# The last stage of a graph network with expert layers: expert number read from the gate rows, the step reordered, the third bias on GpSimd

**Profiler page.** The page is one execution under the profiler, slowest core; times in us unless marked ns, Lnnn a source line. Parts: engine busy times, 40 slices in busy tenths (PEclk is TensorE's granted clock), DMA queues, the critical chain, the costliest instruction groups (busy, mean ns, idle before and its releaser), DMA issues. The chain is left out here.

```text
span 1569.0 us, 29251 instructions
## 1 busy us (share of the span) xinstructions
PE 1325.6 (84%) x7700; PEld 1120.1 (71%) x7701; DVE 754.3 (48%) x2063; ACT 575.5 (37%) x1193; POOL 642.1 (41%) x791
## 2 busy tenths in 40 slices
PE   6999787399998999999999999977767777667773
PEld 5888676288887888888888888865555555555651
DVE  2657744644343444444454444445454554545642
ACT  4877555133232333333323333343432333323330
POOL 2542266647777734412221240014444544545221
PEclk9999888599999999999999999998988889888996
DMA  8465254346667556424433441115455544555335
GB/s 251 136 186 166 88 176 157 127 135 214 203 211 214 189 173 180 134 94 134 136 90 97 130 120 53 47 36 143 125 149 162 169 140 124 154 166 161 110 97 144
DMA packets 182621, 224.46 MB, mean 143 GB/s; under 512 B 33584, under 2 KB 155312, under 8 KB 182576
## 3 DMA queue, kind: packets, MB, share of 16 engines
q1 hardware_dynamic: 140080, 121.16, 25.0%
q0 software_dynamic: 42496, 102.79, 22.5%
HBM read 159.40 MB, written 64.49 MB: 143 GB/s over the span
## 5 line engine op out<-in xcount | busy, mean ns | idle before, releaser
L938 ACT ACTIVATE hsT_hi<-bank 128x512 fp32r<-128x512 f32 x142 | 85.0, 598 | 398.7 <-PE bank L1216 398.7
L1359 PE MATMUL bank<-work 128*64 128x256 f32 x512 | 90.5, 516 | 123.8 <-DMA work<-in_we 123.8
L1702 DVE TENSOR_TENSOR work<-bank,work 128x512 f32<-128x512 f32 x142 | 98.3, 692 | 198.7 <-ACT work L933 99.7
L1192 PE MATMUL bank<-w_hi,xsT_hi 128*128 x568 | 191.7, 419 | 0.0
L1192 PE MATMUL bank<-w_lo,xsT_hi 128*128 x568 | 179.6, 398 | 0.0
L1192 PE MATMUL bank<-w_hi,xsT_lo 128*128 x568 | 176.7, 392 | 0.0
L1359 PEld LDWEIGHTS bank<-work 128*64 128x64 f32 x512 | 45.3, 182 | 158.7 <-issue 114.1
L581 POOL TENSOR_TENSOR ve<-mv,cst 128x4 f32<-128x4 f32 x64 | 13.1, 205 | 349.3 <-DVE mv L1413 348.7
L611 POOL DMA_INDIRECT xs_dram<-xg,slot_now x128 | 126.5, 988 | 51.7 <-issue 33.0
L1695 DVE TENSOR_TENSOR hsT_lo<-bank,hsT_hi 128x512 fp32r<-128x512 f32 x142 | 98.3, 692 | 102.0 <-ACT hsT_hi L938 102.0
L736 POOL DMA_INDIRECT work<-ys_dram,slot_now x128 | 125.5, 980 | 47.4 <-issue 34.1
(11 more groups left out here) (174 smaller groups left out, 2712.0 us busy)
## 6 DMA issues: line engine op xcount, KB each, us to landing
work<-in_we SPq DMA_DIRECT2D x128, 256.0 KB, 4.4
work<-in_w POOLq DMA_DIRECT2D x48, 512.0 KB, 5.6
w_hi<-in_w POOLq DMA_DIRECT2D x48, 512.0 KB, 6.1
work<-xs_dram SPq DMA_DIRECT2D x142, 128.0 KB, 2.1
ys_dram<-work SPq DMA_DIRECT2D x142, 128.0 KB
work<-in_x SPq DMA_DIRECT2D x16, 512.0 KB, 3.8
x_dram<-work SPq DMA_DIRECT2D x16, 512.0 KB, 3.1
n_dram<-work SPq DMA_DIRECT2D x16, 512.0 KB, 3.3
```

Source lines behind the costliest of these rows:

```text
L938: act.activation(hsT_hi[:, i.slot], bank[0][:, :], ACT.Copy).then_inc(hsT_hi_ready, 1)
L1192: mm = pe.matmul(to, a[:, k * P:(k + 1) * P], w[:, ds(w_columns + k * n, n)], start=(a is hi and w is w_hi and k == 0), stop=(a is lo and ...
L1359: mm = pe.matmul(bank[6 + pair][half, j * D:(j + 1) * D], n3T[:, 2 * pair + j, k, half], wsel[:, 2 * pair + j, b, k], start=(k == 0), stop ...
L1702: dve.tensor_tensor(h_sb[:, i.slot], bank[4 + i.slot][:, :], g_sb[:, i.slot], ALU.mult).then_inc(h_done, 1)
```

**Timings so far.**

- time, median of 3: 1569.66 us (1568.11 to 1570.8)
- profiled execution: 1570.75 us, span 1569.0 us
- PE busy: 1325.6 us (84%)
- DVE busy: 754.3 us (48%)
- ACT busy: 575.5 us (37%)
- POOL busy: 642.1 us (41%)
- mean granted TensorE clock: 0.918
- graph experts (L1359) on PE: first at 1082.9 us, last at 1563.6 us

**Task.**

```python
x = x + L0_gnn(layernorm(x), adj, ...)        # attention over 128 graphs of 64 nodes, D = 256
x = x + L0_ffn(layernorm(x), ...)             # top 2 of 8 experts for each token
# the last stage of the kernel:
n = layernorm(x)
h = relu(adj @ (n @ W1) + b1)
h = relu(adj @ (h @ W2) + b2)
x = x + adj @ (h @ W3) + b3
n = layernorm(x)
scores = softmax(mean(n, axis=1) @ Wg + bg)   # one row of 16 for each graph
idx = argmax(scores)
gate = scores[idx]
x = x + gate * (n @ We[idx] + be[idx])        # one of 16 experts for each graph
```

**Change tried.** SyncE reads the expert numbers from `picked`, one row for each graph, which VectorE writes within the gate chain; the cast after the spread stays for the bias gather. The loads of a pair of tiles wait for the experts of that pair alone. TensorE computes the first aggregation of group g+1 within step g, before the spread and the third aggregation; the two halves of the graph experts come behind the first layer and behind the second support; the logits come between the halves of the third support, which now has banks 2 and 3. VectorE's and ScalarE's orders follow. The third bias is added to `x2` on GpSimd instead of to the third layer's sums on VectorE, so that `x3` is one addition for each pair, and `hsum` is gone. The rows `x1` go to a buffer of their own, `x1c`. GpSimd's gathers of a group are in two halves around its second rstd chain.

```diff
@@ -505,8 +506,8 @@
             def load_c(g):
-                wait(sp, x3_done, g.n - 1)
-                sp.dma_start(x2[:, g.slot], tokens4(x1_dram, g.n)).then_inc(x2_in[g.slot], 16)
+                wait(sp, half_sum, g.n)
+                sp.dma_start(x1c, tokens4(x1_dram, g.n)).then_inc(x1c_in, 16)
             def load_adj_c(g):
...
@@ -519,11 +520,13 @@
             straight(FI + 4, FI + 5, stage_f(1, 1))
+            load_c(At(0, 0))
             for par in range(2):
-                load_c(At(0, par))
                 load_adj_c(At(0, par))
 
-            looped(sp, FI + 5, ITEMS, stage_f(1, 1))
+            looped(sp, FI + 5, X2_AT + 10, stage_f(1, 1))
+            load_c(At(0, 1))
+            looped(sp, X2_AT + 10, ITEMS, stage_f(1, 1))
 
...
@@ -531,29 +534,31 @@
 
-            def load_wsel(g):
-
-                sp.wait_ge(expert_ready, g.n + 1)
+            def load_wsel(g, pair):
+
+                if pair == 0:
+                    sp.wait_ge(picked_ready, g.n + 1)
+                    sp.sem_inc(sp_held, 1)
+                wait(sp, out_mm, 2 * g.n - 1 + pair)
                 sp.sem_inc(sp_held, 1)
-                wait(sp, out_mm, 2 * g.n)
-                sp.sem_inc(sp_held, 1)
-                for j in range(GT):
+                for j in (2 * pair, 2 * pair + 1):
                     for b in range(2):
-                        e = sp.value_load(expert[b * NODES:b * NODES + 1, g.slot, j:j + 1],
-                                          min_val=0, max_val=E1 - 1)
+                        row = 2 * j + b
+                        e = sp.value_load(picked[row:row + 1, g.slot, 0:1], min_val=0, max_val=E1 - 1)
                         sp.dma_start(wsel[:, j, b], we[ds(e, 1), :, :].rearrange("e (k p) n -> p (e k) n", p=P)
-                                     ).then_inc(wsel_in[j // 2], 16)
+                                     ).then_inc(wsel_in[pair], 16)
 
             def stage_c(nxt2, nxt, prev, last):
                 def body(h, par):
                     if nxt:
                         load_adj_c(At(h, par, 1))
+                    if nxt2:
+                        load_c(At(h, par, 2))
                     if last:
                         store_out(At(h, par, -2))
                     if prev:
-                        load_wsel(At(h, par, -1))
-                    if nxt2:
-                        load_c(At(h, par, 2))
+                        load_wsel(At(h, par, -1), 0)
+                        load_wsel(At(h, par, -1), 1)
                 return body
...
@@ -722,15 +727,16 @@
 
-            def gather_y(g, part):
-
-                wait(pool, x2_done, g.n - 1)
-                pool.wait_ge(slots_copied, GROUPS + g.n)
-                pool.sem_inc(pool_held, 1)
-                copy_slots(g)
-                pool.wait_ge(slots_copied, GROUPS + g.n + 1)
-                pool.sem_inc(pool_held, 1)
-                for j in range(GT):
+            def gather_y(g, tiles, part):
+
+                if tiles[0] == 0:
+                    wait(pool, x2_done, g.n - 1)
+                    pool.wait_ge(slots_copied, GROUPS + g.n)
+                    pool.sem_inc(pool_held, 1)
+                    copy_slots(g)
+                    pool.wait_ge(slots_copied, GROUPS + g.n + 1)
+                    pool.sem_inc(pool_held, 1)
+                for j in tiles:
                     for c in range(2):
...
@@ -746,6 +752,13 @@
 
+            def add_b3(g):
+
+                pool.wait_ge(n2_done, g.n + 1)
+                pool.tensor_tensor(x2[:, g.slot], x2[:, g.slot],
+                                   gb3_sb[:, :].unsqueeze(1).to_broadcast([P, GT, D]), ALU.add
+                                   ).then_inc(b3_added, 1)
+
             def norm2(g):
...
@@ -754,9 +767,13 @@
                     if nxt2:
-                        gather_y(At(h, par, 2), part)
+                        gather_y(At(h, par, 2), range(0, 2), part)
                     if nxt:
                         norm2(At(h, par, 1))
+                    if nxt2:
+                        gather_y(At(h, par, 2), range(2, GT), part)
+                    if nxt:
+                        add_b3(At(h, par, 1))
                     if prev:
...
@@ -994,7 +1012,7 @@
             def copy_s3(g, pair):
                 act.wait_ge(s3_mm, 2 * g.n + pair + 1)
-                act.activation(sup[:, 2 * pair:2 * pair + 2].rearrange("p j n -> p (j n)"), bank[pair][:, :],
+                act.activation(sup[:, 2 * pair:2 * pair + 2].rearrange("p j n -> p (j n)"), bank[2 + pair][:, :],
                                ACT.Copy).then_inc(s3_ready, 1)
...
@@ -1010,33 +1028,35 @@
                 def body(h, par):
-                    g, gp = At(h, par), At(h, par, -1)
-                    if cur:
-                        hi_agg1(g, 0)
-                        hi_agg1(g, 1)
+                    g1, g, gp = (At(h, par, d) for d in (1, 0, -1))
+                    if cur:
                         relu1(g, 0)
+                        relu1(g, 1)
                     if prev:
                         norm_x3(gp)
                     if cur:
-                        relu1(g, 1)
+                        copy_s2(g, 0)
+                        copy_s2(g, 1)
                     if prev:
                         copy_n3T(gp, 0)
                         copy_n3T(gp, 1)
-                    if cur:
-                        copy_s2(g, 0)
-                        copy_s2(g, 1)
-                    if prev:
-                        exp_lg(gp)
                     if cur:
                         relu2(g, 0)
                         relu2(g, 1)
                     if nxt:
-                        norm_x2(At(h, par, 1))
+                        norm_x2(g1)
+                    if prev:
+                        exp_lg(gp)
                     if cur:
                         copy_s3(g, 0)
                         copy_s3(g, 1)
+                    if nxt:
+                        hi_agg1(g1, 0)
+                        hi_agg1(g1, 1)
                 return body
 
+            hi_agg1(At(0, 0), 0)
+            hi_agg1(At(0, 0), 1)
             straight(0, 1, stage_c(True, True, False))
...
@@ -1252,7 +1272,7 @@
                 pe.wait_ge(adjc_in[g.slot], 32 * (g.used + 1))
-                wait(pe, s3_ready, 2 * g.n)
+                wait(pe, s2_ready, 2 * g.n)
                 for k in range(KD):
...
@@ -1262,15 +1282,15 @@
             def layer1(g):
 
                 pe.wait_ge(agg1_hi_ready, 2 * g.n + 2)
-                wait(pe, b3_added, 2 * g.n)
                 for o in range(KD):
                     cols = slice(o * P, (o + 1) * P)
+                    wait(pe, y3_read, 2 * g.n - 1 + o)
                     for k in range(KD):
                         pe.matmul(bank[2 + o][:, :], gw1_hi[:, k, cols], agg_hi[:, k], start=(k == 0), stop=False)
                         pe.matmul(bank[2 + o][:, :], gw1_lo[:, k, cols], agg_hi[:, k], start=False, stop=False)
-                    if o == 0:
-                        pe.wait_ge(agg1_ready, 2 * g.n + 2)
                     for k in range(KD):
+                        if o == 0:
+                            pe.wait_ge(agg1_ready, 2 * g.n + k + 1)
                         mm = pe.matmul(bank[2 + o][:, :], gw1_hi[:, k, cols], agg_lo[:, k], start=False,
...
@@ -1301,19 +1321,15 @@
 
-            def support3(g):
-
-                pe.wait_ge(h2_ready, 2 * g.n + 1)
-                for r in range(2):
+            def support3(g, pair):
+
+                for j in (2 * pair, 2 * pair + 1):
                     for k in range(KD):
-                        if r == 0 and k == 1:
-                            pe.wait_ge(h2_ready, 2 * g.n + 2)
-                        for pair in range(2):
-                            j = 2 * pair + r
-                            mm = pe.matmul(bank[pair][:, r * D:(r + 1) * D], hT[:, k, j * P:(j + 1) * P],
-                                           gw_sb[:, 2, k], start=(k == 0), stop=(k == KD - 1))
-                            if r == 1 and k == KD - 1:
-                                mm.then_inc(s3_mm, 1)
+                        if j == 0:
+                            pe.wait_ge(h2_ready, 2 * g.n + k + 1)
+                        mm = pe.matmul(bank[2 + pair][:, j % 2 * D:(j % 2 + 1) * D], hT[:, k, j * P:(j + 1) * P],
+                                       gw_sb[:, 2, k], start=(k == 0), stop=(k == KD - 1))
+                mm.then_inc(s3_mm, 1)
 
...
@@ -1360,26 +1376,28 @@
 
-            def stage_c(cur, prev, last):
+            def stage_c(nxt, cur, prev, last):
                 def body(h, par):
-                    g, gp, gl = (At(h, par, d) for d in (0, -1, -2))
-                    if cur:
-                        aggregate1(g)
+                    g1, g, gp, gl = (At(h, par, d) for d in (1, 0, -1, -2))
+                    if cur:
+                        layer1(g)
                     if last:
                         graph_expert(gl, 0)
                     if cur:
```

(103 more changed lines are left out.)

**Forecast.** The prediction took the last stage to be bound by the expert-weight loop, period about 31.5 us. Saving most likely 4.5 us a step gave 63 us over 14 steps, plus 4 us at the ends: 1503 us, range 1472 to 1530.

**Effect.** The kernel now needs 5.4% less time.

| | before | after |
|---|---|---|
| time, median | 1569.14 us (1568.11 to 1570.8, 4 runs) | 1485.25 us (1480.18 to 1486.16, 4 runs) |
| ratio | | 0.9458, 95% interval 0.9435 to 0.9481 |
| span of the profiled execution | 1569.0 us | 1482.9 us |
| number of the first to the 15th group, 14 periods | 1064.38 to 1519.69 us: 32.52 us each | 1060.35 to 1436.72 us: 26.88 us each |

The last line is read from the timeline, at the last small operation that makes the expert number (L1794 before, L1810 after). 14 periods of 5.64 us are 79.0 of the 86.1 us between the spans. The first number comes 4.0 us earlier, the 16th another 2.8 us; the rest, behind it, is 0.3 us.

What follows compares the result with a forecast made beforehand.

Steps and rivals of the forecast that it cites:

- What bounded the kernel: Last stage: TensorE waits 7.2 us per step for expert weights, in a loop taking 9.3 us from expert number to matmul.
- The number's gain: Expert number leaves with the gate chain, not through spread matmul and cast; logits come later, so only some 0.6 us gained.
- The first layer inside the wait, 3.05 us: TensorE's first layer runs inside the wait for expert weights instead of behind it, taking 3.05 us out of the loop.
- The clock, up to 1.7 us: First expert group takes 3.68 us after long idle time, the second 1.95 us; a shorter wait may return up to 1.7 us.
- What is left: About 3 us of the weights' wait remains in a step of about 27 us; TensorE's own work does not bound yet.
- GpSimd's 22.5 us of work: Twelve indirect DMAs, two rstd chains and a third bias make 22.5 us on GpSimd, close to a step of about 27 us.
- The third bias on GpSimd: The bias add costs GpSimd 2.4 us or more a step, while VectorE loses 1.4 us of bias adds.
- The sum: The gains in the weights' loop together give 3.7 to 5.4 us a step, most likely 4.5 us.

**Why the prediction was right.**

The forecast was 1503 us, within 1472 to 1530 us; the time was 1485.25 us.

- **What bounded the kernel: right.** The main cause of the gain is that before the change a loop set the period of the last stage (expert number, load of the experts' weights, expert matmuls, next number), and the change shortens it. TensorE waited 7.3 us a step for weights before, and 0.8 us after. With nothing changed but the source of the number, the kernel before took 1499.65 us, 65 us less, a period of 28.0 instead of 32.5 us.
- **The number's gain: mis-sized.** The forecast gave it 0.6 us a step, since the logits come later in the new order. Taking it out of the finished change cost 3.7 us a step (period 30.55 instead of 26.88 us, 1532.67 us), and it was worth 4.5 us alone in the old order. Two things were left out. The weight loads themselves go faster when they start at the gate rows: 8.5 us instead of 9.9 us for the eight issues, and 8.0 us instead of 9.5 us to the experts (the last load of the first pair has then landed after 7.0 us; the rest is TensorE's own order). And the shorter idle time keeps TensorE's clock up for the experts, 1.95 us instead of 3.3 to 3.7 us.
- **The first layer inside the wait, 3.05 us: not a gain that stands alone.** Moving only the experts behind the first layer and the second support, in the old order, made the kernel slower, 1590.0 us: the transposes and the logits moved back too. All of the change but the number's source gained 1.8% on before (1532.67 us), 2.0 us a step. In the change the aggregation stands ahead and the logits between the halves of the third support; which part of the new order makes the difference was not tried.
- **The clock, up to 1.7 us: right in place, given back elsewhere.** The experts fell from 3.68 and 1.95 us to 1.95 us each. But the second half of the third support now follows an idle time of some 3 us, and in eight of 13 steps it takes 2.8 to 3.8 us instead of 1.99 us, in one at a granted clock of 0.53; that support costs 1.4 us a step more in the mean. It stands ahead of the spread matmul and the cast of the number, so in those steps the bias gather, and with it the new period, waits for it. The Trainium skill, page "TensorE: Matmul & The Clock Gate", section "Part 1: The HAM clock gate", says that the clock goes to 1.2 GHz behind idle time and to 2.4 GHz behind busy time; the granted 0.50 and 1.00 of these stretches agree.
- **What is left: right in size, wrong in name.** The forecast left 3 us of the weights' wait and a step of about 27 us; the step is 26.9 us, and PE waits 4.0 us in it, but 3.0 us of them for VectorE's row sums. The new limit is the loop of the experts' bias gather: VectorE waits for its landing (6.7 us each time) before it sums the next rows; behind that come the logits, the spread and the cast of the number, which the next gather needs, and, on GpSimd, the rstd chain, the row gathers and the third bias, which stand ahead of it. In nine of 13 steps the cast comes last, in four GpSimd's chain. With the gather done only for the first group the kernel took 1424.39 us, 22.8 us a step, 22.3 us in its steady part with TensorE 97% busy, so the weights' loop is not longer than that. The forecast named GpSimd's 22.5 us of work as close to the limit. The terms it lists add up to 21.4 us (twelve times 1.27, twice 1.9, and 2.4 us); GpSimd was busy 17.0 us a step, without the 0.3 us between two indirect DMAs. Above all it counted only a sum of work, and missed that GpSimd's, VectorE's and TensorE's work stand in one chain.
- **The third bias on GpSimd: close to neutral.** Put back on VectorE, the time could not be told from that of the change (ratio to before 0.9449 against 0.9458). A second such addition on GpSimd cost 20 us: with it GpSimd's chain comes last in every step. With no such addition on GpSimd, the bias gather waits for the cast of the number in every step, and little is won.
- **The sum.** 5.6 us a step against a forecast of 4.5 us are, over 14 periods, 16 of the 18 us between forecast and result. The forecast had the new period right (27 against 26.9 us) only because it also took the period of before too short, 31.5 us from one step of the timeline where the mean of 14 is 32.5 us. That the two errors cancel is luck, and so is the size of the gain in part: the number's term was far too small, the first layer's did not come alone, and the new period is set by a loop that the forecast did not have.

So 65 us come from the earlier number alone and 29 us from the rest alone (1.8% of 1569 us); together they give 84 us, which fits the loop through the bias gather that stops the period at 26.9 us. Not tried alone were the loads by pairs, the buffer `x1c`, the two halves of GpSimd's gathers and the orders of VectorE and ScalarE; what each gives of the 29 us is not shown. Not settled is why the loads go faster: with the number from the gate rows they also start some 4 us ahead of the bias gathers, and the two were not parted. With the gathers left out the eight issues still took 8.5 us, the same as with them, which speaks against the gathers for the issue time; but the loads then landed a median 3.0 us behind their issue instead of 4.0 us, so the gathers do slow the landing.

**What to carry to other kernels.**

When a value computed on the chip selects the next load, follow the loop from value to load to use to next value, and send the value off at the first place where it exists; that was worth more than filling the wait with other work. When such a loop is shortened, look for the next loop through engines that stand idle part of the time: GpSimd was idle 37% of the time here, VectorE 42%, and both were still links in the chain that set the period. Where two ways lead to the same instruction, look at several steps: an engine that ended just before it need not be what it waited for. Take the period from many steps, not from one.

**What the runs showed of the hardware.**

- An idle time of TensorE can cost more than itself. Behind 7.2 us of waiting, 16 expert matmuls took 3.68 us at a granted clock of 0.50, and 1.95 us at 1.00. Behind the 3.6 us wait ahead of the logits, the next matmuls ran at 0.53. The length of the wait alone does not decide it: behind waits of 2.5 us the same eight matmuls took 3.4 and 3.6 us in two steps, and behind one of 3.3 us 1.99 us.
- Eight weight loads of 256 KB took SyncE 9.8 to 9.9 us to issue when it read the number from the cast tile, and 8.3 to 8.5 us when it read it from the gate rows. What makes the difference is not settled.
- The bias gathers, four indirect DMAs of some 0.95 us each on GpSimd, landed 3.9 to 7.3 us behind their issue (median 5.0 us) in after. Without them the 256 KB loads landed a median 3.0 us behind their issue, with them 4.0 us.
